# GpSimd rounds two chunk pairs of the batch next to last, and ScalarE copies one contraction out behind the last silu

**Trace summary.** One profiled execution on the slowest core, in us unless ns is written; L12 is line 12 of the kernel. 1 busy time (PEld: TensorE's weight loads), 2 busy tenths in 40 slices (PEclk: granted clock), 3 DMA queues, 4 the chain that ended last, 5 costly groups with the idle time before them and its releaser, 6 DMA issues.

```text
span 251.7 us, 4471 instructions
## 1 busy us (share of the span) xinstructions
PE 235.2 (93%) x1512; PEld 147.9 (59%) x1520; DVE 212.2 (84%) x374; ACT 204.1 (81%) x356; POOL 167.1 (66%) x160
## 2 busy tenths in 40 slices
PE   7988899999999999899999999999999999998794
PEld 4743477777867777657567354454545545364563
DVE  3888889898878787484799998998999999899874
ACT  4665864868686868889999999998989989899630
POOL 5044524689899897596855769959195591936954
PEclk9999999999999999999999999999999999999999
DMA  5900000004040404030021004040202020020053
GB/s 189 382 2 3 1 0 3 1 0 86 0 83 4 85 0 83 3 65 19 3 56 28 3 0 86 3 83 0 83 4 83 1 69 17 3 83 0 19 193 126
DMA packets 22247, 12.28 MB, mean 49 GB/s; under 512 B 17248, under 2 KB 21600, under 8 KB 21968
## 3 DMA queue, kind: packets, MB, share of 16 engines
q1 hardware_dynamic: 21952, 11.73, 17.2%
q10 hardware_dynamic: 272, 0.26, 0.3%
HBM read 3.60 MB, written 4.19 MB: 31 GB/s over the span
## 4 chain that ended last, share of the span: by engine, by line
PE 26%; ACT 25%; DVE 23%; issue 13%; POOL 9%; DMA 1%; ACTq 1%; SPq 0%; POOLq 0%; another core or an unknown queue 0%; DVEq 0%
PE bank L416 8%; DVE r L1471 7%; POOL pre L1136 7%; ACT hid L862 5%; ACT xn L750 4%; ACT pre L839 4%; ACT hid L870 4%; PE bank L513 3%; PE bank L393 3%; DVE pre L1461 2%; DVE stats L1329 2%; POOL st L1083 2%; PE bank L587 2%; DVE bank L1297 2%; ACT wa L830 1%
## 5 line engine op out<-in xcount | busy, mean ns | idle before, releaser
L513 PE MATMUL bank<-xs_t,w1t 128*128 128x512 f16 x256 | 60.4, 379 | 1.4 <-DVE pre L1461 0.5
L1136 POOL TENSOR_TENSOR pre<-pre,wa 128x511 f32<-128x511 f32 x24 | 29.9, 1273 | 32.0 <-DVE pre L1461 32.0
L513 PEld LDWEIGHTS bank<-xs_t,w1t 128*128 128x128 f16 x256 | 23.4, 98 | 29.2 <-DVE pre L1461 2.1
L1076 POOL TENSOR_TENSOR hid<-hid,count 128x1024 f32<-128x1024 f32 x15 | 35.1, 2360 | 7.4 <-ACT hid L728 7.4
L1461 DVE SCALAR_TENSOR_TENSOR pre<-bank,cws,pre 128x511 f32<-128x511 f32 x48 | 33.8, 738 | 3.6 <-ACT pre L839 3.4
L839 ACT ACTIVATE pre<-bank,cb,cws 128x512 f32<-128x512 f32 x48 | 35.5, 799 | 0.9 <-PE bank L513 0.4
L1471 DVE TENSOR_REDUCE r<-hid 128x512 f32<-128x4096 f32 x8 | 35.3, 4411 | 1.0 <-ACT hid L870 1.0
L393 PEld LDWEIGHTS bank<-v_blk,hid 128*128 128x128 f32 x256 | 31.0, 192 | 5.7 <-DVE y_norm L1317 3.3
L862 ACT ACTIVATE hid<-pre 128x1024 f32<-128x1024 f32 x24 | 28.6, 1196 | 4.8 <-POOL pre L1136 4.8
L393 PE MATMUL bank<-v_blk,hid 128*128 128x68 f32 x256 | 31.6, 274 | 0.7 <-DVE y_norm L1317 0.6
L416 PE MATMUL bank<-wp,y_t 128*128 128x256 f32 x128 | 32.0, 380 | 0.0
(11 more groups left out here) (167 smaller groups left out, 502.1 us busy)
## 6 DMA issues: line engine op xcount, KB each, us to landing
out<-h SPq DMA_DIRECT2D x6, 512.0 KB, 2.9
hid<-in_w SPq DMA_DIRECT2D x2, 1024.0 KB, 7.7
wa<-in_w_attn SPq DMA_DIRECT2D x1, 768.0 KB, 4.6
out<-h SPq DMA_DIRECT2D x2, 256.0 KB, 2.5
wp<-in_w_proj SPq DMA_DIRECT2D x1, 256.0 KB, 8.9
out<-h SPq DMA_DIRECT2D x2, 128.0 KB, 2.4
out<-h ACTq DMA_DIRECT2D x1, 256.0 KB, 2.7
shared<-in_emb SPq DMA_DIRECT2D x1, 128.0 KB, 2.1
```

What stands on the lines that cost most here:

```text
L513: mm = nc.tensor.matmul(bank[c % 4][:, :], w1t[:, j, c * P:(c + 1) * P], xs_t[:, b, a, :, j, :], start=(j == 0 and a == 0), stop=(j == DC ...
L1076: nc.gpsimd.tensor_tensor(e, e, count[:, r:r + 1, :].broadcast_to([P, 2, T]), ALU.mult).then_inc(s["weighted"], 1)
L1136: nc.gpsimd.tensor_tensor(pre[:, c % 4, 1:T], pre[:, c % 4, 1:T], side[SIDE.index(c)][:, 1:T], ALU.add).then_inc(side_added[c], 1)
```

**Starting point.**

- time, median of 3 runs: 252.68 us (252.61 to 252.92)
- profiled execution, time: 253.45 us
- profiled execution, span: 251.7 us
- TensorE busy: 235.2 us (93%)
- VectorE busy: 212.2 us (84%)
- ScalarE busy: 204.1 us (81%)
- GpSimd busy: 167.1 us (66%)
- granted TensorE clock, mean over the span: 0.998

**Task.**

```python
# B=8 rows of T=512 tokens, D=256, 16 heads, hidden 1024
h = level_emb[levels(x)] * 0.15
h = h + attn(layernorm(h))                      # causal softmax, projection
h = h + ffn(layernorm(h))

def ffn(x):
    h = bit_linear(x, w1)                       # 256 -> 1024, activations rounded to 8 bits, weights to -1, 0, 1
    h = depthwise_conv1d(h, conv_w, conv_b)     # 3 taps along the tokens
    h = silu(h)
    return bit_linear(h, w2)                    # 1024 -> 256

def act_quant(x):                               # one scale per token
    scale = 127.0 / clip(max(abs(x), axis=-1), 1e-05)
    return clip(round(x * scale), -128, 127) / scale
```

**Change tried.** For batch 6 (`B - 2`) alone, GpSimd rounds pairs 0 and 1 in place of pair 0, and VectorE pairs 2 and 3; the second `round_pooled` stands in GpSimd's program ahead of `finish(4)` and `finish(5)`. Pair 1 of this batch is then stored interleaved, as pair 0 is, and the counts that others wait for are shifted to fit. ScalarE's `put_o(4, 0, 1)`, which stood in its last round of `feed` between the taps of batch 7, now stands behind that batch's two `silu_last`.

```diff
@@ -556,24 +556,25 @@
                     mm = nc.tensor.transpose(bank[4][:, t * P:(t + 1) * P], ht[:, r, 3, t:t + 1].broadcast_to([P, P]), ident)
                 mm.then_inc(s["hs_again"], 1)
 
-            def rounded(r, c, t):
-
-                if c // 2 == POOL_PAIR:
-                    v = hid_q[r][:, 2 * POOL_PAIR:2 * POOL_PAIR + 2, :].rearrange("p c t -> p (c t)")
+            def rounded(r, c, t, pairs=1):
+
+                q = c // 2
+                if q < pairs:
+                    v = hid_q[r][:, 2 * q:2 * q + 2, :].rearrange("p c t -> p (c t)")
                     return v.rearrange("p (t k) -> p k t", k=2)[:, c % 2, t * P:(t + 1) * P]
                 return hid_q[r][:, c, t * P:(t + 1) * P]
 
             def contract(b, r, u):
 
                 pe.wait_ge(s["hid_rounded"], 3 * b + 3)
-                pe.wait_ge(s["pool_rounded"], b + 1)
+                pe.wait_ge(s["pool_rounded"], b + 1 + (b == B - 2))
                 wait(pe, o_copied[u], b)
                 if b == 0:
                     pe.wait_ge(s["h1_ready"], 2 * B)
                 for t in (2 * u, 2 * u + 1):
                     o = bank[6 + u][:, (t % 2) * D:(t % 2 + 1) * D]
                     for c in range(HC):
-                        mm = nc.tensor.matmul(o, rounded(r, c, t), w2t[:, c, :],
+                        mm = nc.tensor.matmul(o, rounded(r, c, t, 1 + (b == B - 2)), w2t[:, c, :],
                                               start=(c == 0), stop=(c == HC - 1))
                 mm.then_inc(o_psum[u], 1)
 
@@ -583,7 +584,7 @@
                 for n in range(HC):
                     c = (n + 2) % HC
                     if c == 2 * POOL_PAIR:
-                        pe.wait_ge(s["pool_rounded"], B + t)
+                        pe.wait_ge(s["pool_rounded"], B + 1 + t)
                     mm = nc.tensor.matmul(bank[t][:, 0:D], rounded((B - 1) % 2, c, t), w2t[:, c, :],
                                           start=(n == 0), stop=(n == HC - 1))
                 mm.then_inc(s["last_psum"], 1)
@@ -879,7 +880,7 @@
             def copy_again(b):
 
                 act.wait_ge(s["hs_again"], 1)
-                act.wait_ge(s["pool_rounded"], b)
+                act.wait_ge(s["pool_rounded"], b + 1)
                 nc.scalar.activation(scale_row, bank[4][:, :], ACT.Copy).then_inc(s["scale_ready"], 1)
 
             def output_scale(b, r):
@@ -918,7 +919,7 @@
                     middle_tap(i + 3, 3)
                     left_tap(i + 3, 4)
                     left_tap(i + 3, 5)
-                if live[0]:
+                if i < B - 4:
                     put_o(i, par, 1)
                 if live[3]:
                     middle_tap(i + 3, 4)
@@ -1020,6 +1021,7 @@
                 feed(i, i % 2)
             silu_last(B - 1, 1, 0)
             silu_last(B - 1, 1, 1)
+            put_o(B - 4, 0, 1)
             output_scale(B - 3, 1)
             put_o(B - 3, 1, 0)
             put_o(B - 3, 1, 1)
@@ -1136,9 +1138,8 @@
                 nc.gpsimd.tensor_tensor(pre[:, c % 4, 1:T], pre[:, c % 4, 1:T], side[SIDE.index(c)][:, 1:T],
                                         ALU.add).then_inc(side_added[c], 1)
 
-            def round_pooled(b, r):
-
-                q = POOL_PAIR
+            def round_pooled(b, r, q=POOL_PAIR):
+
                 v = hid[:, r, 2 * q:2 * q + 2, :].rearrange("p c t -> p (c t)")
                 g = v.rearrange("p (t k) -> p t k", k=2)
                 pool.wait_ge(s["scale_ready"], b + 1)
@@ -1222,6 +1223,7 @@
             low_part(B - 1)
             for i in range(B - 3):
                 feed(i, i % 2)
+            round_pooled(B - 2, 0, 1)
             finish(B - 4)
             finish(B - 3)
             finish_half(0)
@@ -1495,11 +1497,12 @@
             def round_hidden(b, r, q):
 
                 dve.wait_ge(s["scale_ready"], b + 1)
-                if q == (POOL_PAIR == 0):
+                last = b == B - 2
+                if q == 1 + last:
                     for u in range(2):
                         wait(dve, o_psum[u], b - 1)
                 V.tensor_tensor(hid_q[r][:, 2 * q:2 * q + 2, :], pair(r, q), bank[5][:, :].unsqueeze(1).broadcast_to([P, 2, T]),
-                                ALU.mult).then_inc(s["hid_rounded"], 1)
+                                ALU.mult).then_inc(s["hid_rounded"], 1 + (last and q == HC // 2 - 1))
 
             def round_last(t):
 
@@ -1521,7 +1524,7 @@
                     right_outer(i + 2, 4)
                     right_outer(i + 2, 5)
                 if live[1]:
-                    for q in range(1, HC // 2):
+                    for q in range(1 + (i + 1 == B - 2), HC // 2):
                         round_hidden(i + 1, 1 - par, q)
                 if live[3]:
                     left_outer(i + 3, 1)
```

**Predicted.** The bound was taken to be the last batch's serial chain at the kernel's end; nothing gained from removed work, turn_top(7) about 1.5 us later: 252.68 + 1.5 = 254.2 us, range 253.7 to 255.0, slower 92%.

**Effect.** Run time went up by 1.0%.

| | before | after |
|---|---|---|
| time, median | 252.94 us (252.61 to 253.48, 6 runs) | 255.35 us (254.0 to 257.52, 6 runs) |
| profiled execution, time | 253.45 us | 255.11 us |
| profiled execution, span | 251.7 us | 253.3 us |
| mean granted clock of that execution | 0.998 | 0.993 |

The changed kernel is slower: ratio 1.0105, 95% interval 1.0057 to 1.0154. Its times also spread over 3.5 us, where those of before lie within 0.9.

What follows compares the result with a forecast made beforehand.

Steps and rivals of the forecast that it cites:

- Nothing gained at the front: Before the last reduction: VectorE's dropped rounding (1.16 us) and ScalarE's dropped copy (0.89 us) leave last silu near 235.96, reduction ending 240.61.
- The late contraction: On TensorE: contract(5, 1, 1) waits for bank 7 until about 236.8 us, was 233.94; turn_top(7) about 1.5 us later.
- the three halves: On TensorE before turn_top(7): contract(5, 1, 1) and batch 6's contractions, 1.92 + 3.65 = 5.57 us, to about 242.35.
- The clock: On TensorE, idle nearly 3 us before the late contractions: a lower granted clock would add more; unsized, some room in the range.
- GpSimd's rounding "fits inside": On GpSimd: batch 6's second rounding, 2.15 us more, ends near 237.6 us and fits inside the late contractions' time.
- the copies between: On ScalarE: the copies between TensorE's three late contractions fit inside their time, to about 242.35 us, adding nothing.

**Why the prediction was right in its mechanism and wrong in its size.**

**The main cause.** ScalarE's copy of the contraction of batch 4's second half (`put_o(4, 0, 1)`) frees the PSUM bank that batch 5's second contraction needs. Moved behind the last silu, it makes TensorE idle 3.0 us and start that contraction at 237.16 us instead of 233.94. Batch 6's two contractions and the last `turn_top`, in which TensorE turns the last batch's maximum over the hidden units, queue behind it, and the last batch's chain is serial from there. At full clock this is 1.34 us (the tail from the last reduction's start to the last addition's end went from 12.39 to 13.73 us). On top, TensorE's clock fell to half after the idle time in one of the two traced executions, for another 1.45 us (16 matmuls in 3.35 us in place of 1.91). The mean clocks and times of most others are like that one's, and with the gap filled by matmuls no execution was. With the copy moved alone the kernel took 255.63 us; with the copy put back and GpSimd's two roundings kept, 253.25 us; the kernel before, measured beside these two, took 252.88 us.

**Nothing gained at the front: right.** The prediction said that neither VectorE's relief nor ScalarE's dropped copy would bring the last silu forward. VectorE's idle time before the reduction grew from 1.03 to 2.38 us, and from the reduction of batch 6 to that of batch 7 it took 12.91 us (223.62 to 236.53) against 12.99 (223.20 to 236.19).

**The late contraction: right, to 0.2 us of its cost.** The prediction said that TensorE would start near 236.8 us, finish the three halves near 242.35 and turn the maximum 1.5 us late. The trace has 237.16, 242.56 and a tail 1.34 us longer. Its last reduction starts 0.34 us later than in the trace before (236.53 against 236.19); counted from there, the late contraction starts after 0.63 us, where the prediction's times give 0.61. With 22 matmuls that nothing needs in the gap, which keep the clock at 0.997 or more, the kernel took 254.26 us, where 254.2 was predicted. That all of TensorE's matmuls wait behind one agrees with what the Trainium skill states in TensorE: Matmul & The Clock Gate, section Step-by-step: what each phase is for: matmuls stay in program order and only weight loads are pulled ahead. Here batch 6's 32 matmuls start at 238.90, behind the 16 that start at 237.16, though GpSimd's rounding had ended at 237.98 and the copy that frees their first bank at 238.07.

**The clock: this step failed.** The prediction saw that TensorE would idle "nearly 3 us" and that a lower clock "would add more", but gave it no term in the sum, only "some room" in a range that ended at 255.0. By the mean clocks it was the usual case. Of ten executions of the changed kernel eight had a mean clock of 0.993 or less (in one of these the trace puts the dip near the start, and the tail has the full clock; that one took 255.11 us), and two had 0.998 and 0.999. In the other trace, of an execution of 255.51 us, the granted clock went from 1.00 to 0.50, 1.2 GHz, after TensorE had idled, and came back to full near 239 us. The Trainium skill names these two levels in TensorE: Matmul & The Clock Gate, section Part 1: The HAM clock gate (the "warmup" mystery), with the half rate as the state of an idle engine. This trace agrees, with 0.50 after 3.00 us without a matmul; the first trace stayed at 1.00 after 3.03 us. The sum should have been 252.68 + 1.4 + 1.4, or 255.5 us, for the likeliest execution, with 254.2 as the better case.

**GpSimd's rounding "fits inside": right for the changed kernel, not for free.** With the roundings alone, batch 6's contraction waits for GpSimd's second one, which ends 1.4 us after the reduction has started, and the tail grows by 0.48 us (12.87 against 12.39). The longer wait for the bank hides that.

**The bank and the copies behind it.** With the copy left where the change put it, but batch 5's second contraction written to a bank that is free, it ran at 233.36 us again, and the kernel took 253.95 us at the median and 253.30 to 254.13 us in the six executions with a clock of 0.997 or more. The tail was 13.03 us, so 0.70 of the 1.34 us is the wait for the bank. The other 0.64 us comes from the order of ScalarE's copies: the next ones come 0.7 us later behind the moved one, and batch 6's contraction waits for them. Without that delay GpSimd's second rounding, which ends only 0.1 us earlier there, would still leave about 0.5 us. The prediction held that the copies between "fit inside", which is so only while the longer wait for the bank hides them.

**What stays open.** One execution of the changed kernel took 255.0 us at a clock of 0.998; it left no trace. Two more, 256.89 and 257.52 us at 0.987, may have had a low clock near the start as well as in the tail, or one that lasted longer: with the bank freed another 1.1 us later, a traced execution with a mean of 0.987 took 257.80 us, and its clock stood at 0.50 from 236 to 239 us and at 0.54 from 239 to 243. Which of the two it was isn't known. For every execution without a trace only the mean clock is known, and not where it fell. The kernel before, too, had three executions of 28 at 0.993 or less, up to 256.3 us.

**What to carry to other kernels.**

A copy out of PSUM is also the release of a bank: before one is moved later, look up which contraction waits for that bank and what stands behind it in TensorE's order, and which later copies it pushes back, because a piece of work that filled a wait for nothing can end up in the last serial chain. Then price the idle time that this opens on TensorE twice, as a late start and as the clock that may fall after it; 16 matmuls at half clock cost about as much here (1.44 us) as the late start itself (1.34 us). Where a wait can't be avoided, matmuls into a free bank that nothing needs can fill it: here the median was 1.1 to 1.4 us lower with them.

**What the runs showed of the hardware.**

In two traced executions of the same program TensorE had no matmul for 3.00 and 3.03 us. In the first the granted clock then stood at 0.50 from 236 to 239 us, in the second it stayed at 1.00. By how long TensorE had idled before the late contractions in each kernel's trace, the executions with a mean clock of 0.993 or less were:

- 0 of 4 at 0.55 us (the gap filled with 22 matmuls)
- 3 of 28 at 1.28 us (the kernel before)
- 0 of 10 at 1.78 us (GpSimd's two roundings alone)
- 4 of 10 at 2.25 us (the late contraction in another bank)
- 8 of 10 at 3.0 us (the changed kernel; the one traced with its dip near the start is among them)
- 4 of 6 at 3.07 us (the copy alone)
- 4 of 4 at 4.08 us (the bank freed another 1.1 us later)

The mean over the span doesn't tell where the clock fell: the two traces of the changed kernel have 0.993 and 0.991, one with the dip at 10 to 15 us and one with it at 236 to 239 us.
